# Bias rows widened to the full array, split parts in pairs, and other places for the node stages

### What does this kernel compute?

```python
x = relu(edge_attr @ W_v2e + b_v2e)
alpha = leaky_relu(sum((x @ W_K + b_K) * att_r, per head), 0.2)
ex = exp(alpha - segment_max(alpha, seg)[seg])        # seg = src
out = segment_sum((x @ W_V + b_V) * ex / segment_sum(ex)[seg], seg) + att_r
out = layernorm(out) * ln0_g + ln0_b
out = layernorm(out + relu(out @ W_rff + b_rff)) * ln1_g + ln1_b
out = relu(concat(relu(out), nodes) @ W_upd + b_upd)
return layernorm(nodes + out)
```

### What was edited?

The operands of the bias products get 128 rows: `one_row` is all ones, and `bias_two` holds the two bias rows and 126 rows of zeros. One bias product of 512 columns serves two bins of a node product; it goes first where the place in the order is 2 modulo 4, else last. The product that opens a bin now stands at the bin's first split part. Split parts are those with 1 or 2 modulo 4 (74 of 147, before 73). Fourteen or more stage constants change, and VectorE takes the stages of one place in another order.

```diff
-TAKE, MAKE_Y, ADD_ATT, STATS_Y = 4, 5, 6, 7
-ROOT_Y, SCALE_Y, NORM_Y, TURN_Y = 8, 9, 10, 10
-GAIN_Y, SHIFT_Y, Y_T, PRODUCT_1 = 11, 13, 15, 15
-MAKE_Z, STATS_Z, ROOT_Z, SCALE_Z, NORM_Z = 21, 22, 23, 24, 25
-TURN_Z, Z_T, PRODUCT_2, LOAD_X = 27, 32, 32, 23
-UPDATE, RESIDUE, STATS_R, ROOT_R, SCALE_R, NORM_R = 36, 38, 39, 40, 41, 42
+TAKE, MAKE_Y, ADD_ATT, STATS_Y = 3, 3, 7, 7
+ROOT_Y, SCALE_Y, NORM_Y, TURN_Y = 9, 9, 11, 11
+GAIN_Y, SHIFT_Y, Y_T, PRODUCT_1 = 11, 11, 14, 17
+MAKE_Z, STATS_Z, ROOT_Z, SCALE_Z, NORM_Z = 20, 22, 25, 25, 27
+TURN_Z, Z_T, PRODUCT_2, LOAD_X = 28, 32, 34, 24
+UPDATE, RESIDUE, STATS_R, ROOT_R, SCALE_R, NORM_R = 38, 38, 42, 43, 43, 47
...
-        bias_two = sb("bias_two", [2, W_BIAS], FP32R)
+        bias_two = sb("bias_two", [P, W_BIAS], FP32R)
-        one_row = sb("one_row", [2, P], FP32R)
+        one_row = sb("one_row", [P, P], FP32R)
...
+        def split_no(n):
+
+            return 2 * (n // 4) + n % 4 - 1 if n % 4 in (1, 2) else None
...
+                pool.memset(bias_two[:, :].bitcast(FP32), 0.0).then_inc(consts, 1)
...
-                    if g == 0:
-                        if b >= 2:
-                            pe.wait_ge(acc_down, b - 1)
-                        pe.matmul(to, one_row[:, :], bias_two[:, 2 * D:2 * D + VA], start=True, stop=False)
+                    if g == 0 and b >= 2:
+                        pe.wait_ge(acc_down, b - 1)
+                    splits = [m for m in range(GROUPS * b, GROUPS * (b + 1)) if split_no(m) is not None]
+                    if n == splits[0]:
+                        pe.matmul(to, one_row[:, :], bias_two[:, 2 * D:2 * D + VA], start=(g == 0), stop=False)
...
-                def product(left, w, n, bank, bias, up):
-                    for b in range(sizes[n]):
-                        a = b * D
-                        to = ps[:, bank + a // BANK, a % BANK:a % BANK + D]
-                        for k in range(KC):
-                            pe.matmul(to, left[:, b * KC + k, :], w[:, k, :], start=(k == 0), stop=False)
-                        last = pe.matmul(to, one_row[:, :], bias_two[:, bias:bias + D], start=False, stop=True)
+                def product(left, w, n, bank, bias, up, at_):
+                    for a in range((sizes[n] + 1) // 2):
+                        bins = range(2 * a, min(2 * a + 2, sizes[n]))
+                        all_of = ps[:, bank + a, 0:len(bins) * D].rearrange("p (b n) -> p b n", n=D)
+                        bias_of = bias_two[:, bias:bias + D].unsqueeze(1).to_broadcast([P, len(bins), D])
+                        first = at_ % 4 == 2
+                        if first:
+                            last = pe.matmul(all_of, one_row[:, :], bias_of, start=True, stop=False)
+                        for b in bins:
+                            for k in range(KC):
+                                last = pe.matmul(ps[:, bank + a, b % 2 * D:b % 2 * D + D], left[:, b * KC + k, :],
+                                                 w[:, k, :], start=(not first and b == bins[0] and k == 0),
+                                                 stop=(first and b == bins[-1] and k == KC - 1))
+                        if not first:
+                            last = pe.matmul(all_of, one_row[:, :], bias_of, start=False, stop=True)
...
                 def nodes_at(at_, general):
                     for n in due(at_, SCALE_R):
                         scale(n, 2)
+                    for n in due(at_, UPDATE):
+                        update(n)
+                    for n in due(at_, RESIDUE):
+                        residue(n)
                     for n in due(at_, STATS_R):
...
-                    for n in due(at_, RESIDUE):
-                        residue(n)
-                    for n in due(at_, UPDATE):
-                        update(n)
                     for n in due(at_, SCALE_Z):
                         scale(n, 1)
+                    for n in due(at_, GAIN_Y):
+                        gain(n)
+                    for n in due(at_, SHIFT_Y):
+                        shift_y(n)
+                    for n in due(at_, MAKE_Z):
+                        make_z(n)
                     for n in due(at_, STATS_Z):
...
-                    for n in due(at_, MAKE_Z):
-                        make_z(n)
-                    for n in due(at_, SHIFT_Y):
-                        shift_y(n)
-                    for n in due(at_, GAIN_Y):
-                        gain(n)
                     for n in due(at_, SCALE_Y):
                         scale(n, 0)
-                    for n in due(at_, STATS_Y):
-...
-                    for n in due(at_, ADD_ATT):
-                        add_att(n)
                     for n in due(at_, MAKE_Y):
...
+                    for n in due(at_, ADD_ATT):
+                        add_att(n)
+                    for n in due(at_, STATS_Y):
...
```

More of the change, by code:

```diff
@@ L633, in high_of_part @@
                         act.wait_ge(part_up, n - 3)
-                    u, v = n % RING, n // 2 % 2
+                    u, v = n % RING, split_no(n) % 2
                     act.activation(high_p[:, v * G:(v + 1) * G, :], rows_in[:, u * G:(u + 1) * G, 0:VA],
@@ L711, in _ @@
                     for at_ in range(n_at):
-                        if at_ < n_part and at_ % 2:
+                        if at_ < n_part and split_no(at_) is not None:
                             high_of_part(at_)
@@ L865, in sum_part @@
                     b, g = divmod(n, GROUPS)
-                    u, v, w = n % RING, n % 3, n // 2 % 2
+                    u, v, k = n % RING, n % 3, split_no(n)
                     to = ps[:, b % 2, 0:VA]
-                    if g == 0:
-                        if b >= 2:
-                            pe.wait_ge(acc_down, b - 1)
-                        pe.matmul(to, one_row[:, :], bias_two[:, 2 * D:2 * D + VA], start=True, stop=False)
+                    if g == 0 and b >= 2:
[3 more added lines that the diff above has]
+                        pe.matmul(to, one_row[:, :], bias_two[:, 2 * D:2 * D + VA], start=(g == 0), stop=False)
                     pe.wait_ge(hot_v, n + 1)
-                    if n % 2:
-                        pe.wait_ge(low_made, n // 2 + 1)
+                    if k is not None:
+                        pe.wait_ge(low_made, k + 1)
                     for j in range(G):
@@ L877, in sum_part @@
                         ends_here = g == GROUPS - 1 and j == G - 1
-                        if n % 2:
-                            pe.matmul(to, of, high_p[:, w * G + j, :], start=False, stop=False)
-                            last = pe.matmul(to, of, low_p[:, w * G + j, :], start=False, stop=ends_here)
+                        if k is not None:
+                            w = k % 2 * G + j
+                            pe.matmul(to, of, high_p[:, w, :], start=False, stop=False)
+                            last = pe.matmul(to, of, low_p[:, w, :], start=False, stop=ends_here)
                         else:
                             last = pe.matmul(to, of.bitcast(FP32), rows_in[:, u * G + j, 0:VA],
-                                             start=False, stop=ends_here)
+                                             start=(g == 0 and j == 0), stop=ends_here)
                     last.then_inc(part_up, 1)
@@ L913, in nodes_at @@
                             pe.wait_ge(up_read, n)
-                        product(z_t, w_upd, n, 6, D, product2)
+                        product(z_t, w_upd, n, 6, D, product2, at_)
                     for n in due(at_, PRODUCT_1):
@@ L918, in nodes_at @@
                             pe.wait_ge(z_read, n)
-                        product(y_t, w_rff, n, 4, 0, product1)
+                        product(y_t, w_rff, n, 4, 0, product1, at_)
                     for n in due(at_, TURN_Y):
@@ L995, in _ @@
                        .then_inc(masks_made, 1)
-                vec.wait_ge(consts, 7)
+                vec.wait_ge(consts, 8)
                 vec.tensor_scalar(ident[:, :], diff[:, :], 0.0, None, ALU.is_equal)
@@ L1023, in split_weights @@
                     vec.wait_ge(params_in, 16 * (len(params) + len(rows_of)))
-                    vec.tensor_copy(one_row[:, :], ones[0:2, :])
+                    vec.tensor_copy(one_row[:, :], ones[:, :])
                     vec.tensor_scalar(which[:, 1:2], diff[0:2, 0:1], -1.0, None, ALU.mult)
@@ L1034, in split_weights @@
                                                   bias_out[:, :], ALU.mult, ALU.add))
-                    vec.tensor_tensor(bias_two[:, :], bias_row[:, :], bias_out[:, :], ALU.subtract)
+                    vec.tensor_tensor(bias_two[0:2, :], bias_row[:, :], bias_out[:, :], ALU.subtract)
                     for parts, raw in ((w_in, raw_in), (w_va, raw_va)):
@@ L1265, in low_of_part @@
                 def low_of_part(n):
-                    u, v = n % RING, n // 2 % 2
-                    vec.wait_ge(high_made, n // 2 + 1)
+                    u, v = n % RING, split_no(n) % 2
```

(19 more changed lines are left out.)

### What did one profiled run look like?

One profiled execution on the slowest core, in us unless ns is written; L12 is line 12 of the kernel. 1 busy time (PEld: TensorE's weight loads), 2 busy tenths in 40 slices (PEclk: granted clock), 3 DMA queues, 4 the chain that ended last, 5 costly groups with the idle time before them and its releaser, 6 DMA issues.

```text
span 1789.9 us, 32051 instructions
## 1 busy us (share of the span) xinstructions
PE 1732.3 (97%) x10054; PEld 1461.9 (82%) x10055; DVE 1424.2 (80%) x2864; ACT 1013.3 (57%) x1981; POOL 881.8 (49%) x800
## 2 busy tenths in 40 slices
PE   7999999999999999999999999998799999999985
PEld 5578888888888888888888888887678788878863
DVE  8978778787878787877778777874588999988982
ACT  1256666666666666666666666664344555454452
POOL 0037777777777777777777777775000000000000
PEclk9999999999999999999999999999899999999996
DMA  4446777777777775655555555553898888887831
GB/s 130 165 142 233 234 234 227 229 235 233 222 233 234 228 244 189 192 187 182 190 191 185 183 192 191 182 198 133 339 332 300 313 296 299 299 302 279 299 121 47
DMA packets 129684, 395.77 MB, mean 221 GB/s; under 512 B 21334, under 2 KB 54864, under 8 KB 129632
## 3 DMA queue, kind: packets, MB, share of 16 engines
q1 hardware_dynamic: 84959, 278.93, 48.1%
q0 software_dynamic: 37632, 109.25, 16.1%
q10 hardware_dynamic: 7040, 6.93, 1.1%
HBM read 247.95 MB, written 147.46 MB: 221 GB/s over the span
## 4 chain that ended last, share of the span: by engine, by line
PE 92%; DVE 4%; issue 1%; ACT 1%; DMA 1%; SPq 0%; ACTq 0%; DVEq 0%
PE ps L805 33%; PE ps L793 31%; PE ps L882 10%; PE ps L905 6%; PE ps L879 3%; PE ps L880 3%; PE ps L906 2%; PE ps L731 2%; PE ps L896 1%; PE ps L739 1%; PE ps L749 1%; PE ps L750 1%; PE ps L871 1%; DVE lows L1268 1%; DVE late L1131 1%
## 5 line engine op out<-in xcount | busy, mean ns | idle before, releaser
L515 POOL DMA_INDIRECT binned_rows<-late,at x784 | 877.9, 1120 | 361.3 <-issue 194.4
L805 PEld LDWEIGHTS ps<-w_va,lows 128*128 128x128 f32 x4704 | 586.8, 189 | 45.6 <-DVE late L1176 41.1
L805 PE MATMUL ps<-w_va,lows 128*128 128x264 f32 x4704 | 613.2, 286 | 2.0 <-DVE late L1176 2.0
L793 PE MATMUL ps<-lows,w_in 128*128 128x512 f32 x2352 | 580.5, 394 | 1.2 <-issue 1.2
L793 PEld LDWEIGHTS ps<-lows,w_in 128*128 128x128 f32 x2352 | 427.2, 187 | 91.6 <-issue 1.4
L1122 DVE TENSOR_TENSOR lows<-ps,lows 128x512 fp32r<-128x512 f32 x392 | 269.4, 687 | 91.3 <-ACT ps L572 89.5
L1176 DVE TENSOR_TENSOR late<-ps,late 128x512 f32<-128x512 f32 x392 | 252.5, 687 | 70.6 <-ACT late L585 70.6
L1116 DVE TENSOR_TENSOR lows<-early,lows 128x1024 fp32r<-128x1024 f32 x196 | 240.1, 1225 | 55.1 <-ACT lows L562 54.8
L585 ACT ACTIVATE late<-kept,minus_base 128x32 f32<-128x32 f32 x196 | 63.5, 324 | 386.1 <-DVE kept L1165 386.1
L570 ACT ACTIVATE lows<-ps,cols 128x512 fp32r<-128x512 f32 x392 | 267.2, 682 | 9.6 <-PE ps L793 4.2
L572 ACT ACTIVATE ps<-ps,cols 128x512 f32<-128x512 f32 x392 | 257.0, 656 | 0.0
(11 more groups left out here) (147 smaller groups left out, 1286.3 us busy)
## 6 DMA issues: line engine op xcount, KB each, us to landing
early<-binned_rows SPq DMA_DIRECT2D x147, 819.0 KB, 6.6
early<-in_edge_attr SPq DMA_DIRECT2D x196, 512.0 KB, 4.0
binned_rows<-late SPq DMA_DIRECT2D x49, 477.8 KB
binned_rows<-late,at POOLq DMA_INDIRECT x784
late<-in_x_cols SPq DMA_DIRECT2D x49, 128.0 KB, 2.5
x_update<-late SPq DMA_DIRECT2D x49, 128.0 KB, 2.5
late<-in_x SPq DMA_DIRECT2D x11, 512.0 KB, 8.2
late<-x_update SPq DMA_DIRECT2D x11, 512.0 KB, 9.1
```

The lines of the kernel that those rows point to most:

```text
L515: pool.indirect_dma_start(rows, bass.IndirectOffsetOnAxis(ap=at[:, u, j:j + 1], axis=0), row[:, u, j, :], None, bounds_check=bound, oob_is ...
L793: last = pe.matmul(ps[:, 2 * u + m, :], w_in[b][:, k, m * P:(m + 1) * P], e_t[a][:, u, k, :], start=(k == 0 and a + b == 0), stop=(k == KC ...
L805: last = pe.matmul(ps[:, 4 + j, 0:VA], x_t[a][:, u, k, j * P:(j + 1) * P], w_va[b][:, k, :], start=(k == 0 and a + b == 0), stop=(k == KC ...
```

### How fast was the old version?

| | before |
|---|---|
| time, median of 3 runs (us) | 1790.91 (1790.49 to 1792.9) |
| the profiled execution's own time (us) | 1791.81 |
| its span (us) | 1789.9 |
| busy over the span: TensorE, VectorE, ScalarE, GpSimd | 97%, 80%, 57%, 49% |
| second stage, 1300 to 1700 us: busy TensorE, VectorE, ScalarE (us of 400) | 398.01, 357.58, 195.43 |
| last 50 us: busy TensorE, VectorE, ScalarE (us) | 26.32, 16.95, 15.61 |
| chain that ended last: TensorE | 92% |

### Did it help?

Faster: a run takes 3.1% less time than it did.

The kernel takes 1737.29 us (median of 4 runs, 1733.96 to 1738.88) against 1791.91 us before in the same runs: a ratio of 0.969, with a 95% interval of 0.967 to 0.971.

A forecast was written before the change was run, and what follows sets the result against it. The prediction took TensorE to bound the second stage until VectorE limits it, with at most 48 us to gain. Terms of 7, 10 and 25 us made some 42, less 10 to 15 of waits, about 31: 1760 us, range 1745 to 1776.

The forecast's parts named there:

- TensorE is the limit of the second stage, and less bias work shortens it until VectorE is the limit: Second stage: TensorE full at 100 of 100 us, VectorE at 88.82; less TensorE work shortens it until VectorE limits.
- TensorE loses 42 us of work: Second stage: split parts in pairs, openings and node products together take some 42 us off TensorE's about 440.
- the three terms: TensorE savings in the second stage: split parts in pairs 7 us, opening biases about 10, node product biases 25.
- The node products were given 25 us: One 512-column bias for two bins replaces 0.88 us, saving about 0.5 on each of some 50 pairs.
- The openings were given 10 us: Opening biases with 128 rows hold the follower 0.12 us instead of 0.32; 49 of them save about 10 us.
- Split parts in pairs were given 7 us: The 0.20 us step after a whole FP32 part comes about 37 times instead of 73, saving some 7 us.
- Waits between two nearly full engines keep 10 to 15 us, and about 31 arrive: Second stage: TensorE and VectorE both near full; waits between them keep about 10 to 15 us, so about 31 arrive.
- The cause that was feared: New places make VectorE wait for ScalarE, 4 us in each of 13 batches, ending near 1800 us; slower 0.04.
- The tail hardly changes: The tail was expected to hardly change, beside about 31 us arriving from TensorE's shorter stage.
- the stated range: Kernel time predicted at 1760 us, range 1745 to 1776.

### Why the direction was right and the size was not

The main cause of the measured 54.6 us has two parts. The shorter work of TensorE ended the sums (its last products of table rows) about 35 us sooner: with TensorE's changes alone, in the old places, they ended 33.9 us sooner and the kernel took 1752.6 us. The new places of the node stages shortened the tail, which is what comes after the sums, by 20 us: with the places alone the sums ended where they did (within 1 us), the tail went from 70.2 to 50.0 us, and the kernel took 1771.9 us.

- **TensorE is the limit of the second stage, and less bias work shortens it until VectorE is the limit: right.** The batch of four bins went from 39.13 to 36.08 us, with VectorE busy 97.8 of 100 us. Leaving one VectorE instruction of 1.14 us per batch out of the changed kernel took 0.74 us off each batch and about 9 us off the time; then TensorE was nearly full again, at 99.3.
- **TensorE loses 42 us of work: near in sum, but the three terms were off.** The node products were given 25 us, and their wide biases alone brought 24.4 by the end of the sums, but two errors cancel in that: a pair of bins was said to save 0.5 us, and in the run with that change alone a batch of four pairs lost 2.71 us, 0.68 a pair; and 50 pairs were counted, where 12 of them stand behind the sums and leave 38. The openings were given 10 us, 0.20 each; by the rows they cost 0.51 us with two rows and 0.12 with 128, about 0.39 less each. Split parts in pairs were given 7 us for fewer steps from FP32 to FP32R; by the rows such a step costs nothing, since the FP32 products ahead of it take as much less time as the step is long (1.54 and 0.42 us against 1.73 and 0.23 for two bins and their bias). No run has the pairs alone.
- **Waits between two nearly full engines keep 10 to 15 us, and about 31 arrive: about right, 35.0 arrived, with the luck of the wrong terms above.** Six split parts of 1.47 us, six whole ones of 2.67, four openings of 0.12, four pairs of 1.96 and two turns of 0.88 make 34.9 us of TensorE for a batch after, an estimate from the starts in the timeline. The same sum with openings of 0.51 makes 36.5, and the run with the wide biases alone, where TensorE was full, had 36.42. So TensorE lost 4.2 us of a batch and the batch lost 3.05; the rest, 1.2 us a batch, is some 13 us over the 11.5 batches that 35.0 us make. The cause that was feared, VectorE waiting for a norm placed beside its reader, is half of that, 0.56 us in a batch, and not 4. With the old places a batch took 35.37 us, 0.7 less than with the new.
- **"The tail hardly changes": this step failed.** It was put at nothing without a reason, and it is 20 of the 24 us that the forecast lacked; without it the kernel would have taken about 1757 us, inside the stated range. The places act there through order: each engine takes its instructions in program order, and after the last sum, where there are no parts left to space them, the places only say who stands ahead of whom. ScalarE had the transposed y of the last batch (12) behind the last norm of batch 9, and VectorE the z of batch 12 behind the update of batch 10; TensorE waited 6.2 and 7.6 us for what followed from these. The Trainium skill, "TensorE: Matmul & The Clock Gate", section "Architectural detail: the array is 16× 32×32, not 1× 128×128", says that ScalarE and VectorE are strict first-in, first-out queues; by that rule work at the back waits even when its data is there, and the traces agree: VectorE stood 7.78 us at the update while the product for that z had been done 5.5 us before the update began.
- **That order sets the tail is shown in both directions.** Moving only the stages of the last norm back in the kernel before cut the tail from 70.2 to 55.7 us. Moving those stages of two batches forward again in the changed kernel raised it from 50.1 to 66.8 and the time by 14.6 us; that order also put the update of batch 9 ahead of the y statistics of batch 12, so the price of the old order itself is the 14.5 us of the first of these runs. Of the 20 us that the places brought alone, 12.7 are TensorE's waits (17.3 to 4.6 us) and some 7.5 its clock: in the window of the 7.62 us wait the granted clock was 0.54, which is near the lower of its two levels, 1.2 of 2.4 GHz, and four product records took 2.08 instead of 1.13 us.
- **Less TensorE work was worth nothing in the tail once the order was right.** With TensorE's changes alone the tail was 65.1 us, 5.1 less than before; with the places alone 50.0, and with both 50.1. So the spans of the two changes apart, 39.0 and 19.3 us shorter, promise a little more than the 55.2 that they bring together.

What stays open: the places alone bring the tail to 50.0 us and the moved stages of the last norm to 55.7, and no run tells which share of that difference belongs to VectorE's new order within a place.

### What carries over to other kernels?

Where stages of several batches are laid out in one fixed order on in-order engines, look at the end of the work apart from the steady part: list on each engine which stage stands ahead of which, and move the last stages of old batches behind the first ones of the newest, since that order was worth 20 us here, beside 35 from the cut in the busiest engine's work. When the busiest engine gets shorter work, forecast the steady part by the next engine's busy time per batch, and the tail by its waits. A small bias product need not be small in time if it has a different shape from the products around it: here 0.51 us with two rows and 0.12 with 128.

### What did the runs show of the hardware?

A matmul of two rows among those of 128 costs far more than its columns: the node product's bias took 0.30 us to its follower and made a bin 1.37 us, where 128 rows over twice the columns make two bins 1.96. The opening bias shows it with the columns kept at 264. In the kernel before, one opening of two rows and a whole part of twelve FP32 records stand between these rows of TensorE:

```profile
1477.43 0.28 PE L880 MATMUL ps<-lows 128*128 128x264 f32 x1
...
1480.54 0.48 PE L879 MATMUL ps<-lows 128*128 128x264 f32 x1
```

Of the 3.11 us the first row takes 0.12 and the whole part 2.48: in the kernel after, two whole parts take 5.15 us up to an FP32R product, and in the kernel before one takes 2.67 up to an FP32 product. That leaves an estimated 0.51 us for the opening, and with 128 rows it holds its follower 0.12.

The Trainium skill, "TensorEngine Tiling (Array Packing)", section "Key Properties", says that a change of the tiling mode drains TensorE. The 0.4 us more would fit that, but no run shows whether two rows are such a change or what row counts between 2 and 128 cost, so the rule is not tested here.

The first FP32R product after FP32 ones holds its follower about 0.2 us longer by the recorded starts, at 128 rows too (0.42 against 0.23 us for 512 columns), but the change of type costs nothing: the eight FP32 records ahead of it take 1.54 us up to that start, where eight that FP32 follows take 1.73.
